# A graph network on one core: where VectorE reads an item's block numbers in the two attention stages

## The chip, the cores and the metric

The kernel runs on one core of one Trainium2 chip. The metric is the device time of one execution in microseconds (us); the kernel before took 4297.36 us (median of 3 runs, 4291.48 to 4302.65). Five engines of the core take part, each with its own instruction stream: PE (TensorE, matrix products), DVE (VectorE), ACT (ScalarE), POOL (GpSimd) and SP (SyncE, which here issues transfers). They meet only through semaphores. An instruction stream holds two kinds of instruction. The ones that touch tiles are executed by the engine itself and show in the trace under the engine's name (DVE). Register arithmetic, loads of a register, waits and branches are executed by the engine's sequencer, and show under its name with a q (DVEq).

## The reference

The reference runs four message-passing layers over one graph of 3125 nodes (128 features each) and 50000 edges, which are sorted by target node, with a residual and a layer norm after each. The change touches the first two, both attention layers. For an edge with source node s and target node d, with one or two heads:

```
e      = leaky_relu(xl[s] + xr[d] (+ edge_weight * We), 0.2)      # slope 0.2
logit  = e @ att
alpha  = softmax of the logits over all edges with the same target d
out[d] = sum over those edges of alpha * xl[s]
```

Layer 0 has two heads and no edge term; layer 1 has one head and the edge term. Layer 2 (three sum-aggregation passes) and layer 3 (a perceptron for each edge) are not touched.

## The kernel before

Nodes are padded to 25 blocks of 128; edges are cut into 98 groups of 512. Because the edges are sorted, a group overlaps few blocks, and the kernel walks over 122 items, an item being a pair (group, block). An attention stage (`gat_edges`, called once with two heads and once with one) does for each item i:

- POOL issues four indirect gathers (L760) of the sources' rows into `gath`, into one of four buffers.
- PE transposes them (L772), ACT copies the result into `vs` (L820), and PE adds the targets' rows by a product with the one-hot matrix `hot_t` (L780, L782).
- DVE, `front`: for each head it adds both parts (L881), then applies the leaky step (L885), which must wait for the add; behind both heads it builds the next item's one-hot `hot_t` (L863).
- PE, `mid`: logits, a product of the leaky rows `lk` with `att_b` (L790).
- DVE, `tail`, for item i-2: rescales and adds that item's result (L917) and its sum of weights (L918) into the accumulators of the block.
- DVE, `mid`: masks the logits and takes their maximum (L894), and updates the running negative maximum (L901, L904, L906).
- ACT exponentiates (L837); PE transposes the weights (L799, in the next item), ACT copies them (L844), and PE multiplies them with the gathered rows (L807, two items later).

The order on an engine is the order in which the code is written: `walk` calls `front(i)`, `tail(i-2)`, `back(i-1)`, `mid(i)` for each engine in turn. Items 0 to 4 and the last are written out; the others run in a hardware loop, four items to a turn. For the loop items the blocks' numbers are not known when the program is built. `read_blocks(i)` (L865 to L873) loads two of them into registers of DVE's sequencer: that of item i, which `mid(i)` uses, and that of item i-2, which `tail(i-2)` uses. It consists of an address calculation, a TENSOR_LOAD of two numbers from `groups_blocks`, and register arithmetic with a range assertion for each. In the kernel before it is called between the first head's add and its leaky step:

```
v.tensor_tensor(vs[:, h, :], V[h], vs[:, h, :], ALU.add).then_inc(v_added, 1)
if h == 0:
    read_blocks(i)
v.wait_ge(v_added, before_h + heads * i + h + 1)
v.scalar_tensor_tensor(lk[:, h, :], vs[:, h, :], 0.2, ...).then_inc(leaked, 1)
```

Of the kernel before, what the change touches and what calls it, by code (L numbers as in the profile page):

```python
# [82 lines left out]
def build(nc, t):  # L83

    with ExitStack() as ctx:
# [93 lines left out]
        def wait(e, s, value):  # L179

            if not (isinstance(value, int) and value <= 0):
                e.wait_ge(s, value)

        def hold(e, *waits):

            waits = [(s, v if isinstance(v, int) else e.snap(e.to_reg(v))) for s, v in waits]
            e.wait_ge(consts_in, 16)
            for s, v in waits:  # L190
                wait(e, s, v)
# [523 lines left out]
        def gat_edges(number, heads, dram, att, with_weight, target, sp_head=None, dve_head=None):  # L715
# [15 lines left out]
            def block_of(e, i):  # L731
                return e.value_load(groups_blocks[0:1, bass.ds(i, 1), 2], min_val=0, max_val=NODE_BLOCKS - 1)

            with nc.Block() as block:
                @block.sync
                def _(sp):
                    def item(i, s, turn, s4, turn4):
                        hold(sp, (hot_t_done, before + i - 1), (negs, before + i - 1))
                        sp.dma_start(rel[:, s, :], rel_rows[bass.ds(i, 1), :].broadcast_to([P, GROUP_EDGES])).then_inc(rel_in[s], 16)
                        if with_weight:  # L740
                            hold(sp, (v_ready, before_h + heads * (i - 1)))
                            sp.dma_start(wrow[:, s, :], weight_rows[bass.ds(i, 1), :]).then_inc(w_in[s], 16)

                    if sp_head is not None:
                        sp_head(sp)
                    if with_weight:
                        sp.wait_ge(weight_stored, 16 * SPLIT * SPLIT)
                    in_order(sp, item, number)
                    if not with_weight:
                        sp.wait_ge(weight_split, 5)  # L750
                        for a in range(SPLIT):
                            for b in range(SPLIT):
                                sp.dma_start(weight_rows[:, SPLIT * a + b, :], weight_parts[a]).then_inc(weight_stored, 16)
# [96 lines left out]
                @block.vector  # L850
                def _(v):
                    if dve_head is not None:
                        dve_head(v)
                    target.vector(v)
                    v.memset(ACC[:, 0:NODE_BLOCKS * width], 0.0)
                    v.memset(zsum[:, :, :], 0.0)
                    v.memset(neg_max[:, :, :], -FLOOR).then_inc(cleared, 1)
                    v.wait_ge(cleared, number + 1)

                    def make_hot_t(i, s, turn):  # L860
                        v.wait_ge(rel_in[s], 16 * (turn + 1))
                        wait(v, v_ready, before_h + heads * (i - 1))
                        v.tensor_scalar(hot_t[:, s, :], rel[:, s, :], row, None, ALU.is_equal).then_inc(hot_t_done, 1)  # L863

                    def read_blocks(i):  # L865


                        if isinstance(i, int) and i < 2:
                            blocks["item"] = block_of(v, i)
                        else:  # L870
                            _, (blocks["item"], blocks["tail"]) = nc.values_load_multi_w_load_instructions(
                                groups_blocks[0:1, bass.ds(i, 1), 2:4], engines=(mybir.EngineType.DVE,),
                                min_val=0, max_val=NODE_BLOCKS - 1)  # L873

                    def front(i, s, turn, s4, turn4):

                        for h in range(heads):
                            wait(v, s_ready, before_h + heads * (i - 1) + h + 1)
                            v.wait_ge(v_ready, before_h + heads * i + h + 1)
                            v.wait_ge(g_copied, before_h + heads * i + h + 1)  # L880
                            v.tensor_tensor(vs[:, h, :], V[h], vs[:, h, :], ALU.add).then_inc(v_added, 1)  # L881
                            if h == 0:
                                read_blocks(i)
                            v.wait_ge(v_added, before_h + heads * i + h + 1)
                            v.scalar_tensor_tensor(lk[:, h, :], vs[:, h, :], 0.2, vs[:, h, :], ALU.mult, ALU.max).then_inc(leaked, 1)  # L885
                        if not (isinstance(i, int) and i == ITEMS - 1):
                            make_hot_t(i + 1, 1 - s, turn + s)

                    def mid(i, s, turn, s4, turn4):
                        b = blocks["item"]  # L890
                        for h in range(heads):
                            hold(v, (negs, before + i + 1), (p_ready, before_h + heads * i),
                                 (s_ready, before_h + heads * i + h + 1))
                            v.tensor_tensor_reduce(out=sm[:, h, :], in0=S[h], in1=neg[:, s, :], scale=1.0, scalar=-4 * MASK,  # L894
                                                   op0=ALU.subtract, op1=ALU.max, accum_out=MI[:, h:h + 1]).then_inc(s_masked, 1)

                        old = neg_max[:, bass.ds(b, 1), 0:heads].rearrange("p a h -> p (a h)")
                        new = NEGM[:, 0:heads]
                        v.wait_ge(s_masked, before_h + heads * (i + 1))
                        wait(v, max_done, before + i)  # L900
                        v.scalar_tensor_tensor(new, MI[:, 0:heads], -1.0, old, ALU.mult, ALU.min).then_inc(neg_max_new, 1)  # L901
                        v.wait_ge(neg_max_new, before + i + 1)
                        wait(v, scl_ready, before + i)
                        v.tensor_tensor(DM[:, 0:heads], new, old, ALU.subtract).then_inc(max_step, 1)  # L904
                        hold(v, (max_step, before + i + 1))
                        v.tensor_copy(old, new).then_inc(max_done, 1)  # L906

                    def tail(i, s, turn, s4, turn4):
                        b = blocks.pop("tail") if "tail" in blocks else block_of(v, i)
                        v.wait_ge(scl_ready, before + i + 1)  # L910
                        v.wait_ge(p_ready, before_h + heads * (i + 1))
                        wait(v, acc_done, before + i)
                        for h in range(heads):
                            v.wait_ge(o_ready, before_h + heads * i + h + 1)
                            a_h = acc[:, bass.ds(b, 1), h, :].rearrange("p a d -> p (a d)")
                            z_h = zsum[:, bass.ds(b, 1), h:h + 1].rearrange("p a h -> p (a h)")
                            v.scalar_tensor_tensor(a_h, a_h, SCL[s][:, h:h + 1], O[h], ALU.mult, ALU.add)  # L917
                            last = v.scalar_tensor_tensor(z_h, z_h, SCL[s][:, h:h + 1], ZI[s][:, h:h + 1], ALU.mult, ALU.add)  # L918
                        last.then_inc(acc_done, 1)

                    blocks = {}
                    make_hot_t(0, 0, number * PAIRS)
                    walk(v, front, mid=mid, tail=tail, layer=number)


# [972 lines left out]
```

## Time and profile before

| | us |
|---|---|
| median of 3 runs | 4297.36 |
| the profiled execution | 4295.06 |
| its span on the core | 4293.3 |
| first attention, first to last add (L881) | 106.2 to 910.8 |
| second attention, first to last add (L881) | 989.8 to 1601.2 |

| engine | busy, us | share of the span |
|---|---|---|
| PE | 3411.3 | 79% |
| DVE | 2638.0 | 61% |
| POOL | 2554.6 | 60% |
| ACT | 1615.8 | 38% |

The shares are means over stages that differ: the sum-aggregation passes and the edge perceptron fill the span after about 1610 us and have other limits. What bears on the change are the two stretches from 106 to about 925 us and from 989 to about 1610 us. Instructions of the sequencers are not counted as busy, so a row of DVE that shows idle time may be one in which DVE's sequencer is at work; the sequencer's own rows (DVEq) have to be asked for by line.

### The profile page before, as it was taken

The numbers are of one execution on the slowest core, as the hardware profiler recorded it, in microseconds if no ns is written. First come the engines' busy times: TensorE is split into PE (matmuls) and PEld (weight loads), VectorE is DVE, ScalarE is ACT, GpSimd is POOL, SyncE is SP. The second block draws the span as 40 slices with busy tenths as digits, with TensorE's granted clock in tenths as the row PEclk, the third lists the DMA queues.
The fourth block names the chain that finished last, engine by engine and source line by source line (L and its number), as shares of the span: only waits on it lengthen the run. The fifth ranks groups of instructions, "written<-read, shape, count | busy, mean of one in ns | idle before, by whom it ended". The sixth has DMA issues, their size and how long they took to land. (4 is left out here: it accounts for less than half of the span.)

```text
span 4293.3 us, 91716 instructions
## 1 busy us (share of the span) xinstructions
PE 3411.3 (79%) x20792; PEld 2646.5 (62%) x20793; DVE 2638.0 (61%) x6163; ACT 1615.8 (38%) x3137; POOL 2554.6 (60%) x2650
## 2 busy tenths in 40 slices
PE   6999999977788774676656566666666999999996
PEld 3777777754555543555545445455544888888894
DVE  5888888875666664343334333343345888888884
ACT  3666666644555553111121111211114333333334
POOL 4555555536777766777757777577772444444430
PEclk7999999988999995555566655555567999999998
DMA  3333333322322221222222222222222333333330
GB/s 118 89 98 100 100 99 99 101 69 63 80 80 81 80 70 57 68 68 68 67 62 68 67 67 68 60 69 69 67 68 73 112 107 107 111 107 107 111 90 15
DMA packets 293250, 349.78 MB, mean 81 GB/s; under 512 B 63536, under 2 KB 236755, under 8 KB 292915
## 3 DMA queue, kind: packets, MB, share of 16 engines
q0 software_dynamic: 98528, 229.12, 18.7%
q1 hardware_dynamic: 140481, 92.05, 7.8%
q10 hardware_dynamic: 54162, 27.77, 2.3%
q8 instruction: 24, 0.39, 0.0%
q14 instruction: 55, 0.45, 0.0%
HBM read 332.61 MB, written 16.07 MB: 81 GB/s over the span
## 5 line engine op out<-in xcount | busy, mean ns | idle before, releaser
L988 POOL DMA_INDIRECT gath<-source_rows_narrow,gine_idx x1176 | 1141.9, 971 | 426.7 <-issue 357.4
L1036 DVE TENSOR_TENSOR vs<-psum,gath 128x512 f32<-128x512 f32 x366 | 252.9, 691 | 802.3 <-SPq L973 673.7
L1142 POOL DMA_INDIRECT gath<-source_rows,idx_all x416 | 429.5, 1032 | 507.6 <-DVE vs L1263 351.9
L1002 PE MATMUL psum<-gine_lin,ea 32*128 32x128 f32 x2928 | 278.7, 468 | 543.2 <-DVE vs L1036 513.6
L760 POOL DMA_INDIRECT gath<-source_rows,idx_all x488 | 463.7, 950 | 378.1 <-PE psum L807 263.2
L760 POOL DMA_INDIRECT gath<-source_rows_narrow,idx_all x488 | 463.4, 950 | 207.1 <-issue 134.8
L1002 PEld LDWEIGHTS psum<-gine_lin,ea 32*128 32x128 f32 x2928 | 177.4, 286 | 642.0 <-DVE vs L1036 574.7
L790 PE MATMUL psum<-lk,att_b 128*128 128x512 f32 x732 | 376.4, 621 | 113.9 <-DVE lk L885 113.2
L807 PEld LDWEIGHTS psum<-gath,pt 128*128 128x128 f32 x2928 | 365.1, 192 | 36.8 <-DVE zsum L918 1.8
L1066 ACT ACTIVATE pm<-vs 128x512 f32<-128x512 f32 x186 | 117.1, 630 | 693.3 <-DVE vs L1036 686.6
L1167 PE MATMUL psum<-weight_all,pm 128*128 128x256 f32 x1664 | 377.2, 380 | 0.0
L1011 PE MATMUL psum<-hot,pm 128*128 128x128 f32 x1488 | 355.9, 414 | 19.9 <-ACT pm L1066 19.0
L807 PE MATMUL psum<-gath,pt 128*128 128x128 f32 x2928 | 366.4, 275 | 0.8 <-ACT pt L844 0.8
L1011 PE MATMUL psum<-lk,sm 128*128 128x128 f32 x1440 | 350.4, 420 | 4.4 <-ACT sm L1066 3.1
L885 DVE SCALAR_TENSOR_TENSOR lk<-vs 128x512 f32<-128x512 f32 x366 | 253.4, 692 | 160.1 <-DVE vs L881 150.9
L1011 PEld LDWEIGHTS psum<-hot,pm 128*128 128x128 f32 x1488 | 305.1, 304 | 63.1 <-DVE ACC L1045 46.8
L1066 ACT ACTIVATE sm<-vs 128x512 f32<-128x512 f32 x180 | 113.4, 630 | 607.9 <-DVE vs L1036 546.0
L1167 PEld LDWEIGHTS psum<-weight_all,pm 128*128 128x128 f32 x1664 | 308.7, 191 | 39.0
L1011 PEld LDWEIGHTS psum<-lk,sm 128*128 128x128 f32 x1440 | 301.4, 310 | 45.1 <-ACT sm L1066 20.8
L820 ACT ACTIVATE vs<-psum 128x512 f32<-128x512 f32 x366 | 205.4, 595 | 290.5 <-PE psum L772 290.5
L844 ACT ACTIVATE pt<-psum 128x512 f32<-128x512 f32 x366 | 205.5, 595 | 270.2 <-PE psum L799 261.0
L894 DVE CUSTOM_DVE_ANT_0 sm<-psum,neg 128x512 f32<-128x512 f32 x366 | 244.8, 686 | 94.2 <-PE psum L790 91.6
(241 smaller groups left out, 6143.6 us busy)
## 6 DMA issues: line engine op xcount, KB each, us to landing
rel<-rel_rows SPq DMA_DIRECT2D x244, 128.0 KB
ea<-in_edge_attr_tiles SPq DMA_DIRECT2D x416, 64.0 KB
ea<-in_edge_attr ACTq DMA_DIRECT2D x366, 64.0 KB
gath<-source_rows_narrow,gine_idx POOLq DMA_INDIRECT x1176
gath<-source_rows,idx_all POOLq DMA_INDIRECT x904
rel<-quad_rel_rows SPq DMA_DIRECT2D x104, 128.0 KB
gath<-source_rows_narrow,idx_all POOLq DMA_INDIRECT x488
source_rows<-ACC SPq DMA_DIRECT2D x12, 512.0 KB, 2.9
```

The costliest lines, as they stand in the source:

```text
L760: pool.indirect_dma_start(out=gath[:, i % 4, j, 0:width], out_offset=None, in_=dram, in_offset=bass.IndirectOffsetOnAxis(ap=idx_all[:, i, ...
L790: e.matmul(S[h], att_b[:, att[h], :], lk[:, h, :], start=True, stop=True).then_inc(s_ready, 1)
L807: last = e.matmul(O[h], pt[:, h, j, :], gath[:, s4, j, h * D:(h + 1) * D], start=(j == 0), stop=(j == SUBS - 1))
L885: v.scalar_tensor_tensor(lk[:, h, :], vs[:, h, :], 0.2, vs[:, h, :], ALU.mult, ALU.max).then_inc(leaked, 1)
L894: v.tensor_tensor_reduce(out=sm[:, h, :], in0=S[h], in1=neg[:, s, :], scale=1.0, scalar=-4 * MASK, op0=ALU.subtract, op1=ALU.max, accum_ou ...
L988: pool.indirect_dma_start(out=ring[:, g % RING, j, :], out_offset=None, in_=table1, in_offset=bass.IndirectOffsetOnAxis(ap=gine_idx[:, g, ...
L1002: last = e.matmul(E[:, j, :], ea[rows, s, :], gine_lin[rows, layer, :], start=True, stop=True)
L1011: last = e.matmul(O[s4], pms[s4][:, j * P:(j + 1) * P], hots[s4][:, j, :], start=(j == 0), stop=(j == SUBS - 1))
L1036: v.tensor_tensor(vs[:, s, :].rearrange("p (j d) -> p j d", j=SUBS), E, ring[:, bass.ds(slot, 1), :, :].rearrange("p a j d -> p (a j) d"), ...
L1066: a.activation(pms[s4], vs[:, s, :], ACT.Relu).then_inc(gi["msg"], 1)
L1142: pool.indirect_dma_start(out=gath[:, q % 4, j, :], out_offset=None, in_=table, in_offset=bass.IndirectOffsetOnAxis(ap=quad_idx[:, q, j:j ...
L1167: last = e.matmul(H2[:, j, :], h1[:, h, j * P:(j + 1) * P], w2[h], start=(h == 0), stop=(h == 1))
```

## The change

`read_blocks(i)` is called behind `make_hot_t(i + 1)`, at the end of `front(i)`, instead of behind the first head's add. Nothing is added or removed.

```
                             v.tensor_tensor(vs[:, h, :], V[h], vs[:, h, :], ALU.add).then_inc(v_added, 1)
-                            if h == 0:
-                                read_blocks(i)
                             v.wait_ge(v_added, before_h + heads * i + h + 1)
                             v.scalar_tensor_tensor(lk[:, h, :], vs[:, h, :], 0.2, vs[:, h, :], ALU.mult, ALU.max).then_inc(leaked, 1)
                         if not (isinstance(i, int) and i == ITEMS - 1):
                             make_hot_t(i + 1, 1 - s, turn + s)
+                        read_blocks(i)
```

DVE, first attention, an item of the loop, before (two heads; TENSOR_LOAD and ISA at L871 are the load and its register arithmetic, ISA at L917 and L918 are register arithmetic for the accumulators' addresses):

```order
L881 TENSOR_TENSOR vs<-psum,vs 128x512
L871 ISA
L871 TENSOR_LOAD groups_blocks
L871 ISA x4
L885 SCALAR_TENSOR_TENSOR lk<-vs 128x512
L879 REGISTER_ALU
L881 TENSOR_TENSOR vs<-psum,vs 128x512
L885 SCALAR_TENSOR_TENSOR lk<-vs 128x512
L861 ISA
L863 TENSOR_SCALAR hot_t<-rel,consts 128x512
L917 ISA
L917 SCALAR_TENSOR_TENSOR ACC<-ACC,factors,psum 128x128
```

The same item after the change (lines behind the edit count one less: L883 is L885 of before, L916 is L917):

```order
L881 TENSOR_TENSOR vs<-psum,vs 128x512
L883 SCALAR_TENSOR_TENSOR lk<-vs 128x512
L879 REGISTER_ALU
L881 TENSOR_TENSOR vs<-psum,vs 128x512
L883 SCALAR_TENSOR_TENSOR lk<-vs 128x512
L861 ISA
L863 TENSOR_SCALAR hot_t<-rel,consts 128x512
L871 ISA
L871 TENSOR_LOAD groups_blocks
L871 ISA x4
L916 ISA
L916 SCALAR_TENSOR_TENSOR ACC<-ACC,factors,psum 128x128
```

The load with its six sequencer instructions has moved past two leaky steps, an add and the one-hot, and now stands directly ahead of the first accumulation of item i-2.

DVE, second attention, an item of the loop, before (one head):

```order
L881 TENSOR_TENSOR vs<-psum,vs 128x512
L871 ISA
L871 TENSOR_LOAD groups_blocks
L871 ISA x4
L885 SCALAR_TENSOR_TENSOR lk<-vs 128x512
L863 TENSOR_SCALAR hot_t<-rel,consts 128x512
L917 ISA
L917 SCALAR_TENSOR_TENSOR ACC<-ACC,factors,psum 128x128
```

And after:

```order
L881 TENSOR_TENSOR vs<-psum,vs 128x512
L883 SCALAR_TENSOR_TENSOR lk<-vs 128x512
L863 TENSOR_SCALAR hot_t<-rel,consts 128x512
L871 ISA
L871 TENSOR_LOAD groups_blocks
L871 ISA x4
L916 ISA
L916 SCALAR_TENSOR_TENSOR ACC<-ACC,factors,psum 128x128
```

Here the load has moved past one leaky step and the one-hot.

## Rows read from the trace of the kernel before

**Rows 1.** Busy time by engine in three stretches (start:end, length, then engines).

```profile
core 0: us, PE busy (x) PEld busy (x) DVE busy (x) ACT busy (x) POOL busy (x), PEclk, DMA share, GB/s
404.06:430.20 26.14, 26.14 (x168) 19.36 (x167) 21.85 (x64) 16.93 (x40) 14.93 (x17) 1.00 0.35 99
214.00:900.00 686.00, 683.32 (x4346) 506.24 (x4345) 566.35 (x1658) 443.04 (x1033) 393.45 (x416) 1.00 0.36 100
1020.00:1580.00 560.00, 445.54 (x2443) 282.12 (x2442) 355.86 (x1109) 300.65 (x666) 421.46 (x445) 1.00 0.30 80
```

**Rows 2.** What DVE waited for, 214 to 900 us: total, times, longest.

```profile
DVE lk L885 <- DVE vs L881: 63.6, 103, 0.6
DVE small L901 <- DVE small L894: 16.1, 103, 0.2
DVE vs L881 <- PE psum L782: 14.3, 26, 0.6
```

**Rows 3.** DVE in order of time, one item: start, duration, instruction, idle before it.

```profile
410.52 0.69 DVE L881 TENSOR_TENSOR vs<-psum,vs 128x512 f32<-128x512 f32 x1
411.83 0.69 DVE L885 SCALAR_TENSOR_TENSOR lk<-vs 128x512 f32<-128x512 f32 x1 [0.62 <-DVE vs L881]
412.44 0.68 DVE L881 TENSOR_TENSOR vs<-psum,vs 128x512 f32<-128x512 f32 x1
413.15 0.69 DVE L885 SCALAR_TENSOR_TENSOR lk<-vs 128x512 f32<-128x512 f32 x1
413.76 0.35 DVE L863 TENSOR_SCALAR hot_t<-rel,consts 128x512 bf16<-128x512 bf16 x1
414.02 0.34 DVE L917 SCALAR_TENSOR_TENSOR ACC<-ACC,factors,psum 128x128 f32 x1
...
414.80 0.69 DVE L894 CUSTOM_DVE_ANT_0 sm<-psum,neg 128x512 f32<-128x512 f32 x1
...
416.95 0.69 DVE L881 TENSOR_TENSOR vs<-psum,vs 128x512 f32<-128x512 f32 x1
```

**Rows 4.** The loop's branch on DVE's sequencer, 403.3 to 404.1 us.

```profile
L227 DVEq COMPARE_BRANCH  x1: 56/56/56, 403.4 to 403.4; - x1
L227 DVEq FUSED_REGOPS  x1: 85/85/85, 403.7 to 403.7; - x1
```

**Rows 5.** DVE's sequencer at L871, same item: ns min/median/max, first and last start.

```profile
L871 DVEq FUSED_REGOPS  x3: 81/197/209, 410.5 to 411.5; - x3
L871 DVEq SEQ_ASSERT  x2: 23/23/23, 411.5 to 411.8; - x2
L871 DVEq TENSOR_LOAD <-groups_blocks x1: 525/525/525, 410.7 to 410.7; - x1
```

**Rows 6.** DVE's sequencer, same item, last row before and first behind the leaky step.

```profile
L880 DVEq EVENT_SEMAPHORE  x1: 21/21/21, 412.0 to 412.0; - x1
...
L182 DVEq EVENT_SEMAPHORE  x1: 21/21/21, 413.2 to 413.2; - x1
```

**Rows 7.** Register arithmetic for L917 in two items, and L917 in the first.

```profile
L917 DVEq FUSED_REGOPS  x2: 57/60/64, 413.4 to 413.7; - x2
...
L917 DVEq FUSED_REGOPS  x2: 57/61/65, 407.2 to 407.6; - x2
...
407.57 0.33 DVE L917 SCALAR_TENSOR_TENSOR ACC<-ACC,factors,psum 128x128 f32 x1
```

**Rows 8.** The very last item: a load of one number directly ahead of L917.

```profile
L732 DVEq TENSOR_LOAD <-groups_blocks x1: 316/316/316, 1605.8 to 1605.8; - x1
...
1606.73 0.35 DVE L917 SCALAR_TENSOR_TENSOR ACC<-ACC,factors,psum 128x128 f32 x1 [0.78 <-ACT factors L840]
```

**Rows 9.** Second attention: one item on DVE.

```profile
1304.33 0.69 DVE L881 TENSOR_TENSOR vs<-psum,vs 128x512 f32<-128x512 f32 x1
1305.65 0.69 DVE L885 SCALAR_TENSOR_TENSOR lk<-vs 128x512 f32<-128x512 f32 x1 [0.63 <-DVE vs L881]
...
1306.52 0.34 DVE L917 SCALAR_TENSOR_TENSOR ACC<-ACC,factors,psum 128x128 f32 x1
...
1307.70 0.69 DVE L894 CUSTOM_DVE_ANT_0 sm<-psum,neg 128x512 f32<-128x512 f32 x1 [0.71 <-PE psum L790]
...
1309.19 0.69 DVE L881 TENSOR_TENSOR vs<-psum,vs 128x512 f32<-128x512 f32 x1
```

**Rows 10.** What POOL waited for, 1020 to 1580 us.

```profile
POOL gath L760 <- issue: 122.9, 402, 0.4
POOL gath L760 <- PE psum L807: 15.9, 43, 0.5
```

More of the change, by code:

```diff
@@ L881, in front @@
                             v.tensor_tensor(vs[:, h, :], V[h], vs[:, h, :], ALU.add).then_inc(v_added, 1)
-                            if h == 0:
-                                read_blocks(i)
                             v.wait_ge(v_added, before_h + heads * i + h + 1)
@@ L887, in front @@
                             make_hot_t(i + 1, 1 - s, turn + s)
+                        read_blocks(i)
                     def mid(i, s, turn, s4, turn4):
```

## The prediction

> **What bounds the kernel now.** I read the page's parts 1 and 2 first, to find the attention stages, then the busy time by stretch, then what DVE and POOL waited for, then DVE in order of time with its sequencer's rows.
>
> In the first attention both PE and DVE look full: PE is busy in 683.3 of 686.0 us, DVE in 566.4 [rows 1]. PE's figure says little, since the ends of matmuls are modelled. DVE's waits say more: of its 119.6 us of idle time, 63.6 are the gap between the first head's add and its leaky step (103 times, 0.62 each), 16.1 the wait of L901 for its own engine's L894, and only 14.3 name another engine, PE, 26 times [rows 2]. In the item shown nothing on DVE waits for another engine from one add to the next, and it takes 416.95 - 410.52 = 6.43 us [rows 3]. The 26 waits named PE come once in a loop turn of four items, where DVE's own sequencer is branching: the compare at 403.4, the first arithmetic behind it at 403.7, the add at 404.06 [rows 1, 4]. So I read the first attention as one closed chain on DVE and its sequencer; a turn of four items takes 430.4 - 404.06 = about 26.3 us, 6.6 per item. Whatever lengthens that chain lengthens the kernel 122 times.
>
> The second attention is another case. POOL's busy time of 421.5 us [rows 1], its pauses of 122.9 between one gather and the next (402, 0.31 each) and its 15.9 of waits for PE [rows 10] make 560.3 of 560 us: POOL has no other idle time. Of the 15.9, 43 x 0.31 = 13.2 would be a pause anyway, so 2.7 us can be won there, 3 over the whole stage.
>
> **What the change removes.** The gap between add and leaky step is the load. Its six sequencer instructions take 81 + 525 + 209 + 23 + 197 + 23 = 1058 ns, and the rows run from 410.5 to 411.8, so about 0.2 us lies between them [rows 5]; with the pause behind the last I take 1.27 us. The add covers 0.69 of it. What is left is the 0.62 of idle time; behind the second head's add, where no load stands, the leaky step follows after 413.15 - 412.44 - 0.68 = 0.03 [rows 3]. Moving the load saves 0.62 - 0.03 = 0.58 us per item, on the chain.
>
> **What it adds.** The question is what covers the 1.27 us in the new place. The engine's work ahead of L917 there is the second leaky step and the one-hot: L917 starts 414.02 - 413.15 = 0.87 after the leaky step. But the sequencer cannot start before the leaky step does. Its last row before is at 412.0; the next is at 413.2, when the leaky step, whose semaphore comes from the add, has just been let go [rows 3, 6]. So while an instruction waits for its semaphore, the sequencer behind it stands, and the 0.87 must also hold all that it does today. It finishes L917's arithmetic at 413.4 + 0.06, which by L917's start leaves a lead of 0.5 us; in the item where it does most, at 407.2 + 0.07, with L917 at 407.57, a lead of 0.3 [rows 3, 7]. I take the middle, 0.41. With 0.05 for handing L917 over after its arithmetic (1.27 + 0.05 - 0.41), L917 comes 0.91 us later than today, counted from the leaky step.
>
> The kernel shows such a place already: in its very last item a load of one number (316 ns against 525) stands directly ahead of L917, with nothing behind which to hide, and DVE stands idle for 0.78 [rows 8]. That bounds the price from a neighbouring case; the two-number load has one arithmetic and one assertion more and the longer load, so 0.9 with 0.41 of cover is of the same size.
>
> Behind L917 the sequencer has no lead left. Up to the mask L894 it has eight or so instructions to do, and the engine needs 414.80 - 414.02 = 0.78 [rows 3]; I put the sequencer's need at 0.85 (an estimate from the durations in [rows 7] with pauses), so 0.07 more. Nothing else takes the delay up: in the item shown the mask does not wait for PE [rows 3].
>
> Net, first attention: 0.91 + 0.07 - 0.58 = 0.40 us per item, times 122 = 49 us. The earlier leaky step lets PE start L790 earlier, but PE's result is not what DVE waits for, so nothing is won. The one-hot, and with it the next transfer of SP, come 0.58 earlier relative to the add; both have a whole item of time. ACT's exponentials, PE's transposes and the gathers follow DVE's slower beat.
>
> Second attention: here the mask waits 0.71 for PE's logits [rows 9], and these come 0.6 earlier with the leaky step. By the same count the sequencer reaches the mask not before about 2.3 to 2.5 us after the leaky step, against 1307.70 - 1305.65 = 2.05 today: it loses 0.25 to 0.5 of the 0.6, and DVE's item shrinks from 4.86 (1309.19 - 1304.33) to some 4.6 or 4.7. POOL needs 4 x (0.947 + 0.31) = 5.0 per item (421.46 / 445 = 0.947) [rows 1, 10], so only the 3 us above are won.
>
> The sum on the profiled execution: 4295.06 + 49 - 3 = 4341. The median of the runs lies 2.3 above that execution, so I forecast 4343 us.
>
> For the range: the lead differs by item, 0.3 to 0.5, and the sequencer's need up to the mask can be nothing or 0.15 more. That makes 0.82 to 1.17 of delay, 0.24 to 0.59 net, 29 to 72 us, so 4323 to 4366 with the second attention and the median.
>
> **A rule against this.** The item shows the sequencer standing from 412.0 to 413.2 behind an instruction that waits [rows 6]. The Trainium skill (Perfetto Trace Analysis, section Per-instruction lifecycle, on DVE instructions) says otherwise: the instruction goes into a wait queue, and the sequencer is free for the next before the semaphores are satisfied. The same skill (Advanced Engine Details and Errata, section Engine Queue Depths) gives VectorE eight places. By that rule the load would run under the second head's add and be done when L917 is due. The rows of this case disagree, but it is a rival, below.
>
> **The rivals.**
>
> *The load is hidden in its new place, and the kernel gets faster.* If the sequencer ran ahead past the waiting leaky step, it would start at 412.0 [rows 6] and be done with the load at 413.3, ahead of L917 at 414.02. Then 0.58 x 122 = 71 us leave DVE's chain, less what PE takes back, which has 2.7 us of 686 idle by its modelled rows [rows 1]. Between a win of 71 and none: 4226 to 4297; nearer to PE's row, 4285 or so. It decides where the sequencer's first row of the load lies: before the second leaky step's start or behind it. Against it stands the item shown, where 1.1 us without a sequencer row end exactly with the leaky step's start. Chance 0.07; I give 0.03 of that to no measurable change.
>
> *PE's beat returns.* If the 26 waits at the loop's turn are PE's and not the branch's, a slower DVE finds PE's result ready there: 14.3 / 26 = 0.55 per turn [rows 2], 0.14 per item, 17 us less over 122 items: 4326. For it: the profile names PE. Against it: the branch rows [rows 4], and the same gap in the second attention, where POOL sets the beat. Chance 0.12.
>
> *The delay has cover that I don't see*, such as a load that runs while the engine's queue is full, and takes back all but 0.1 us of the net per item: within 12 us of now, say 4305. Chance 0.07.
>
> *The change does nothing of the kind*, because the program is ordered otherwise than written: the order of DVE's instructions shows the load moved in every loop item, so less than 0.01.
>
> **Numbers.** My forecast, 4343, has 0.74. About 0.3%, 13 us, is what a measurement of this kernel can tell from no change. Slower by more: 0.74 + 0.12 and half of the third rival, 0.89 rounded down. Within: 0.03 and the other half, 0.07 rounded up. Faster: 0.04. The range, 4320 to 4366, holds my own cases and PE's beat (4326), 0.86 together.
>
> **What would show it.** In the changed trace the gap ahead of the first leaky step falls from 0.62 to about 0.03, and one of about 0.9 stands ahead of L916 (L917 of before), in all loop items of both stages; the first sequencer row of the load follows the last leaky step's start by about 0.2. The first attention's item grows from 6.6 to 7.0, and the second's stays at 5.0, with POOL's waits for PE nearly gone. I am wrong if the load's rows lie ahead of the second leaky step's start, if no gap stands ahead of L916, or if the first attention's item stays under 6.7.

## The result, and the profile after

The changed kernel takes 4342.83 us (median of 5 runs, 4338.41 to 4347.6), the kernel before 4297.36 (5 runs, 4291.48 to 4302.65): a ratio of 1.0106, with a 95% interval from 1.0095 to 1.0117. It is slower by about 45 us, and the forecast was 4343. The profiled execution of after takes 4338.41 us, 43.4 more than that of before.

By stage, from the first add of L881 to the last in the two profiled executions:

| | before, us | after, us | difference | forecast |
|---|---|---|---|---|
| first attention | 804.6 | 844.4 | +39.8 | +49 |
| one loop turn in it (four items, median) | 26.34 | 27.90 | +1.56 | +1.60 |
| second attention | 611.5 | 615.6 | +4.1 | -3 |
| one loop turn in it (mean of 29) | 20.20 | 20.33 | +0.13 | about -0.1 |

The forecast's time came true, but with two terms off in opposite directions: 9 us too much in the first attention, 7 too little in the second. The first comes from outside the steady beat. Among the 121 intervals from an item's first add to the next item's, two stand out in before, the second with 8.58 and the last but one with 10.93 us; in after the same two take 6.88 and 8.33, which is 4.3 us back, and three near the start don't change. The other 116 grew by 44.7 us together, 0.39 each.

How much of these 4.3 us the change gave is not shown, since the two intervals differ among runs of the same code. In e2 and e9 below, whose first attention is that of before, the two take 19.1 and 17.7 us together (19.5 in before); in e1 and e3, which have the load in a late place, 14.6 and 17.1 (15.2 in after). In the longer of the two a single load is slow. The load's rows over the whole kernel (ns min/median/max), before:

```profile
L871 DVEq TENSOR_LOAD <-groups_blocks x240: 520/524/4124, 120.5 to 1601.3; - x120
```

and after:

```profile
L871 DVEq TENSOR_LOAD <-groups_blocks x240: 520/524/1605, 121.8 to 1646.4; - x120
```

The slowest lies at 891.3 us in before and at 937.1 in after, in that interval. Why it is slow there stays open.

An item of after to set beside [rows 3], in DVE's order of time (start, duration, instruction, idle before it):

```profile
404.63 0.69 DVE L881 TENSOR_TENSOR vs<-psum,vs 128x512 f32<-128x512 f32 x1
405.36 0.69 DVE L883 SCALAR_TENSOR_TENSOR lk<-vs 128x512 f32<-128x512 f32 x1
405.97 0.68 DVE L881 TENSOR_TENSOR vs<-psum,vs 128x512 f32<-128x512 f32 x1
406.69 0.69 DVE L883 SCALAR_TENSOR_TENSOR lk<-vs 128x512 f32<-128x512 f32 x1
407.30 0.35 DVE L863 TENSOR_SCALAR hot_t<-rel,consts 128x512 bf16<-128x512 bf16 x1
408.48 0.35 DVE L916 SCALAR_TENSOR_TENSOR ACC<-ACC,factors,psum 128x128 f32 x1 [0.83 <-issue]
...
409.32 0.69 DVE L893 CUSTOM_DVE_ANT_0 sm<-psum,neg 128x512 f32<-128x512 f32 x1
...
411.45 0.69 DVE L881 TENSOR_TENSOR vs<-psum,vs 128x512 f32<-128x512 f32 x1
```

Read it against [rows 3] step by step. From the first add to its leaky step: 0.73 us, 1.31 before, so 0.58 less. From the second leaky step to L916 (L917 of before): 1.79, 0.87 before, so 0.92 more. From there to the mask: 0.84, 0.78 before. The whole item: 6.82, 6.43 before. The two items don't have the same place in the loop turn: that of [rows 3] is the turn's second, this one the third. By place, first to fourth, the item grew by 0.54, 0.29, 0.40 and 0.31 us (medians). In the mean of the loop's items the steps are 0.58 less, 0.92 more and 0.09 more. The load's own rows on DVE's sequencer in that item (ns min/median/max, first and last start), which answer to [rows 5]:

```profile
L871 DVEq FUSED_REGOPS  x3: 75/197/209, 406.9 to 407.9; - x3
L871 DVEq TENSOR_LOAD <-groups_blocks x1: 525/525/525, 407.0 to 407.0; - x1
L871 DVEq SEQ_ASSERT  x2: 23/28/33, 407.8 to 408.1; - x2
```

They begin 0.2 us behind the second leaky step's start (406.69) and end at 408.1, while the engine has been idle since the one-hot's end at 407.65. The engine's waits over the stage say the same of all items (total, times, longest; answers to [rows 2]):

```profile
DVE ACC L916 <- issue: 82.4, 98, 1.0
DVE small L900 <- DVE small L893: 15.5, 99, 0.2
DVE vs L881 <- issue: 13.7, 25, 0.6
```

The 63.6 us between add and leaky step are gone; 82.4 us stand ahead of L916 instead, 0.84 each. The gap at the loop's turn is as long as before, 0.55 each, but its releaser is no longer PE. The profile names nobody who is waited for there, so it is put down to the branch ([rows 4] shows it in the same place).

Busy time in the two stages (start:end, length, then each engine; answers to [rows 1], the second shifted by 40 us since the stage comes later):

```profile
core 0: us, PE busy (x) PEld busy (x) DVE busy (x) ACT busy (x) POOL busy (x), PEclk, DMA share, GB/s
214.00:900.00 686.00, 672.03 (x4085) 475.81 (x4131) 550.15 (x1576) 432.09 (x983) 391.55 (x394) 1.00 0.35 94
1060.00:1620.00 560.00, 460.87 (x2401) 272.32 (x2428) 366.11 (x1104) 298.95 (x663) 424.99 (x442) 1.00 0.32 79
```

In the first stage every engine does less in the same time, DVE by 1658 to 1576 instructions: one chain got longer, and all followed it. The granted clock is full (1.00, the level of 2.4 GHz) as before. In the second stage POOL is busier, 425.0 us for 442 gathers against 421.5 for 445, and its waits (answer to [rows 10]) show why it doesn't gain:

```profile
POOL gath L760 <- issue: 129.0, 423, 0.3
POOL gath L760 <- PE psum L807: 6.3, 19, 0.5
```

The waits for PE fell from 15.9 to 6.3, as forecast. But POOL still fills the stretch, and each gather takes longer. That is the term that failed, and the last experiments are about it.

### The profile page after: what moved, and what is told of

Read it like the earlier page. It is cut to its first block and busy times, and to the rows that moved or that the text cites. A ratio compares the mean times of both kernels' runs of the same rounds, so it can differ in the third digit from the quotient of the medians.

```text
span 4336.6 us, 91624 instructions
## 1 busy us (share of the span) xinstructions
PE 3464.0 (80%) x20700; PEld 2641.2 (61%) x20793; DVE 2667.7 (62%) x6163; ACT 1629.7 (38%) x3137; POOL 2585.0 (60%) x2650
## 3 DMA queue, kind: packets, MB, share of 16 engines
q0 software_dynamic: 98528, 229.12, 19.1%
## 5 line engine op out<-in xcount | busy, mean ns | idle before, releaser
L1141 POOL DMA_INDIRECT gath<-source_rows,idx_all x416 | 429.2, 1032 | 507.3 <-DVE vs L1262 351.8
L760 POOL DMA_INDIRECT gath<-source_rows,idx_all x488 | 485.2, 994 | 398.3 <-PE psum L807 283.6
L760 POOL DMA_INDIRECT gath<-source_rows_narrow,idx_all x488 | 470.4, 964 | 203.4 <-issue 142.1
L790 PE MATMUL psum<-lk,att_b 128*128 128x512 f32 x732 | 398.9, 633 | 37.8 <-DVE lk L883 36.0
L1010 PE MATMUL psum<-hot,pm 128*128 128x128 f32 x1488 | 359.3, 417 | 19.5 <-ACT pm L1065 18.5
L837 ACT ACTIVATE pm<-sm,small 128x512 f32<-128x512 f32 x366 | 262.6, 718 | 138.3 <-DVE small L900 134.3
L881 DVE TENSOR_TENSOR vs<-psum,vs 128x512 f32<-128x512 f32 x366 | 252.2, 689 | 75.6 <-PE psum L782 56.0
```

The lines of the kernel that those rows point to most:

```text
L760: pool.indirect_dma_start(out=gath[:, i % 4, j, 0:width], out_offset=None, in_=dram, in_offset=bass.IndirectOffsetOnAxis(ap=idx_all[:, i, ...
L790: e.matmul(S[h], att_b[:, att[h], :], lk[:, h, :], start=True, stop=True).then_inc(s_ready, 1)
L837: a.activation(pm[:, h, :], sm[:, h, :], ACT.Exp, bias=NEGM[:, h:h + 1], accum_out=ZI[s][:, h:h + 1]).then_inc(p_ready, 1)
L1010: last = e.matmul(O[s4], pms[s4][:, j * P:(j + 1) * P], hots[s4][:, j, :], start=(j == 0), stop=(j == SUBS - 1))
L1141: pool.indirect_dma_start(out=gath[:, q % 4, j, :], out_offset=None, in_=table, in_offset=bass.IndirectOffsetOnAxis(ap=quad_idx[:, q, j:j ...
```

## The experiments

All were timed beside the kernel before. Its median was 4296.21 us beside e1 to e4, 4293.81 beside e5 to e8 and 4293.69 beside e9 and e10; most expectations reckon from 4297, so a total is best read by its ratio. A turn is a loop turn of four items (median), as above; "first" and "second attention" are the times from its first add to its last in the profiled execution.

**One attention at a time.** If the terms add up, the first attention carries nearly all.

```
e1: in the head loop:    if h == 0 and heads == 1: read_blocks(i)
    behind the one-hot:  if heads == 2: read_blocks(i)
e2: the reverse (heads == 2 in the old place, heads == 1 in the new)
```

> The load is moved in the first attention alone; the second keeps it between add and leaky step. My theory (the delay arises on DVE's sequencer ahead of L917 in the first attention, +39 us there by the changed trace): 4297 + 39 = 4336 us, and the second stage as in the kernel before, 611 us from first to last add. Rival (the two stages share the loss, or the loss is a general slowing of the gathers): clearly under 4325.

> The load is moved in the second attention alone. By the prediction (POOL sets the beat, 3 us to win): 4294 us. By the changed trace, where the second stage is 4 us longer and some gathers take 1.0 to 1.1 us instead of 0.95: 4301 us. If the second stage is bound by DVE after all: under 4280 or over 4310.

Measured: e1 4337.35 us, ratio 1.0099 (1.0083 to 1.0114), turn in the first attention 27.91, second attention 611.3 us; e2 4299.01, 1.0008 (0.9999 to 1.0017), second attention 617.9 us. The ratios add up to the change's. Of its 1.06%, 0.99 come from the first attention. Moving the load in the second alone saves nothing: the 3 us of gain that the prediction put there are not there.

**Does the sequencer pass a waiting instruction?** The load goes ahead of the one-hot, directly behind the second leaky step.

```
-                        if not (isinstance(i, int) and i == ITEMS - 1):
+                        read_blocks(i)
+                        if not (isinstance(i, int) and i == ITEMS - 1):
                             make_hot_t(i + 1, 1 - s, turn + s)
-                        read_blocks(i)
```

> As the change, but the load stands ahead of the next item's one-hot instead of behind it, in both stages. My theory (what counts is that nothing long enough stands between the last leaky step and L917 to hide the load): the first attention's item again 6.9 to 7.0 us, 4335 to 4345 us. Rival (the price comes from the load standing behind the one-hot): under 4320. On the side: if gathers are slowed by the one-hot with DVE idle behind it, the long gathers vanish and the second stage is some 7 us shorter than in the changed kernel.

Measured: 4336.15 us, 1.0098 (1.0083 to 1.0114), turn 27.92. The sequencer's last row before the leaky step and the load's rows:

```profile
L880 DVEq EVENT_SEMAPHORE  x1: 21/21/21, 406.0 to 406.0; - x1
...
L871 DVEq FUSED_REGOPS  x3: 81/197/209, 407.2 to 408.2; - x3
```

And the engine in the same stretch:

```profile
407.22 0.69 DVE L883 SCALAR_TENSOR_TENSOR lk<-vs 128x512 f32<-128x512 f32 x1
408.71 0.35 DVE L863 TENSOR_SCALAR hot_t<-rel,consts 128x512 bf16<-128x512 bf16 x1 [0.79 <-issue]
409.04 0.35 DVE L916 SCALAR_TENSOR_TENSOR ACC<-ACC,factors,psum 128x128 f32 x1
```

Nothing but the leaky step stands between 406.0 and the load, and yet the load begins at 407.2, with the leaky step. So the sequencer stands behind an instruction whose semaphore is unmet, for 1.2 us here, and the rule that it is free for the next one (the Trainium skill, Perfetto Trace Analysis, section Per-instruction lifecycle) doesn't hold in this place. The gap went to the one-hot, since that is now behind the load, with about the same length (0.79 us here) and the same price by the turn. The guess on the side came out in part: the second attention takes 612.4 us, 3.2 less than in after and not 7, and the long gathers became fewer but did not vanish (27 against 70, counted below).

**What would the hidden load be worth?** Three kernels take the load's wait out of the first attention: one number behind each add (e4), no load at all (e5, which leaves out the reading of each item's numbers: one fixed number, read once ahead of the stage, serves all items, so its results are not the layer's), and the whole load behind the second add (e6).

```
e4:  if heads == 1: read_blocks(i)
     elif h == 0: blocks["item"] = block_of(v, i)
     elif not (isinstance(i, int) and i < 2):
         blocks["tail"] = v.value_load(groups_blocks[0:1, bass.ds(i, 1), 3], ...)
e5:  if h == 0 and heads == 1: read_blocks(i)
     elif h == 0: blocks["item"] = blocks["tail"] = fixed
     ahead of the stage:  if heads == 2: fixed = block_of(v, 0)
e6:  if h == heads - 1: read_blocks(i)      # both attentions; one head: as before
```

> First attention alone: the load of two numbers is split; item i's number is loaded behind the first head's add, item i-2's behind the second head's add, where the sequencer of before stands for 1.1 us. The second attention as before. My theory (DVE's sequencer chain is the bound): the gap behind the first add falls from 0.62 to about 0.1 and the one behind the second stays at 0.03, 0.5 us per item, 61 us: 4236 us, if nothing else takes over. Rival (PE, busy in 683 of 686 us, is the bound as well): 4285 to 4297 us.

> First attention alone, and part of the computation is left out: no item's block numbers are read; one number, read once ahead of the stage, serves all items (so every item's result goes to one block). The second attention as before. My theory now, from the split load's trace: PE's own beat lies just under DVE's, at about 26.2 us for a loop turn of four items against 26.34, so taking the load away altogether gives 26.0 to 26.2 and 4287 to 4293 us. Rival (PE had room, and the split load missed its gain for another reason, such as the slowed gathers): DVE's chain loses 0.6 per item, a turn of about 23.9, 4297 - 74 = 4223 us.

> First attention alone: the whole load of two numbers stands behind the second head's add instead of the first's; the second attention as before. My theory (DVE's sequencer stands still only behind an instruction whose semaphore is not there, not behind one that merely queues for the engine): the load's first row lies 0.2 to 0.3 us after the first leaky step's start, well ahead of the second add's, and the gap ahead of the second leaky step is 0.25 to 0.3 instead of 0.62: DVE's item is 0.3 shorter, PE then sets the beat, a turn of 26.2, 4289 to 4297 us. Rival (the sequencer stands behind any instruction that has not begun): the load's first row follows the second add's start, the gap is 0.62 again, a turn of 26.34, 4297 us.

Measured:

| | us | ratio (95%) | first attention, us | turn | second attention, us |
|---|---|---|---|---|---|
| e4 | 4297.29 | 1.0006 (0.9997 to 1.0015) | 795.6 | 26.18 | 615.9 |
| e5 | 4302.06 | 1.002 (1.001 to 1.003) | 796.9 | 26.18 | 623.5 |
| e6 | 4286.37 | 0.9985 (0.9975 to 0.9994) | 795.8 | 26.18 | 611.8 |

Here my theory of DVE's chain fell in part. In e4 I had expected it to give back all that the load cost, 4236 us. It gave a turn of 26.18, 0.16 under before; so did e5, which has no load at all. The rival that I had put beside it, PE as a bound of its own, was the right one. What DVE waits for from 214 to 850 us (total, times, longest), in e4:

```profile
DVE sm L898 <- PE psum L790: 35.1, 146, 0.3
DVE small L905 <- DVE small L898: 15.2, 97, 0.2
```

in e5:

```profile
DVE sm L896 <- PE psum L790: 53.0, 170, 0.5
```

and in e6:

```profile
DVE sm L894 <- PE psum L790: 28.2, 145, 0.3
DVE lk L885 <- DVE vs L881: 19.5, 97, 0.3
```

The mask waits for PE's logits, which stand in no wait of [rows 2]. PE for its part waits for nobody: its list of waits from 214 to 850 us is empty in e4, e5 and e6. So 26.18 is PE's own beat, and it lies only 0.04 us per item (0.16 / 4) under the kernel before. The change was as one-sided as it could be: there was next to nothing to win by taking the load off DVE's chain, and what was put on it counted nearly in full (0.92 + 0.09 - 0.58 = 0.43 us by the steps, 0.39 by the item).

e6 also sharpens what the sequencer does. Its rows for the load,

```profile
L871 DVEq FUSED_REGOPS  x3: 81/197/209, 405.7 to 406.7; - x3
```

and the engine around them:

```profile
405.50 0.69 DVE L885 SCALAR_TENSOR_TENSOR lk<-vs 128x512 f32<-128x512 f32 x1
406.11 0.68 DVE L881 TENSOR_TENSOR vs<-psum,vs 128x512 f32<-128x512 f32 x1
406.96 0.69 DVE L885 SCALAR_TENSOR_TENSOR lk<-vs 128x512 f32<-128x512 f32 x1 [0.17 <-DVE vs L881]
```

The load stands behind the second add in the program, and starts at 405.7, ahead of that add's own start at 406.11. The add's semaphores were met and it only queued for the engine: such an instruction the sequencer does pass. From 405.7 on it has the rest of the first leaky step and the whole add as cover, and of the load's 1.27 us only 0.17 show here, and 0.20 in the mean of the stretch (19.5 / 97).

The totals of e4 and e5 don't follow their first attentions. Both hold the kernel before's second attention unchanged, and it took 615.9 and 623.5 us instead of 611.5. In e4 the stages behind it, unchanged too, took 6.6 us more than in before (2698.6 against 2692.0 from the last add to the end). So e5's 4302 lies over the 4287 to 4293 expected, though its turn came out as expected. e6's 4286 lies under its 4289 to 4297 by 2.6 us, less than the 3.5 that the kernel before took less beside it than 4297.

**Is the price the load's length?** The load twice in the new place (e7), and a shorter load, without the range checks on its two numbers, in the new place (e8) and in the old (e10), all in the first attention alone.

```
e7:  e1, but behind the one-hot:  if heads == 2: read_blocks(i); read_blocks(i)
e8:  e1, and in the load:  skip_runtime_bounds_check_because=... if heads == 2 else None
e10: the kernel before, with the same edit of the load
```

> As the change in the first attention, but the load is done twice in its new place; the second attention as before. My theory (nothing is left there to hide it): each item 1.27 us longer, a turn of 27.9 + 5.1 = 33.0 us, 4337 + 155 = 4492 us. Rival (part of a load runs beside something else, or PE's or ACT's work takes over): a turn under 32, under 4450 us.

> As the change in the first attention, but the loaded numbers are not checked against their range: the two assertions and the register arithmetic for them go, the load proper and its address stay; the second attention as before. My theory (the price is the length of the sequencer's work, whatever it does): the load falls from 1.27 to about 0.7 us, the gap ahead of L917 of before from 0.8 to about 0.3, DVE's item is 0.2 shorter than in the kernel before, and PE sets the beat: a turn of 26.2 to 26.4, 4290 to 4299 us. Rival (what costs is the register load itself, 0.525 us, in that place): the gap stays over 0.6 and the time over 4325 us.

> The kernel before with the load in its old place, between the first add and the leaky step, but in the first attention without the range checks. My theory (a load of 0.7 us hides under the add of 0.69 as well as in the new place): the gap ahead of the first leaky step falls from 0.62 to about 0.1, PE sets the beat with a turn of 26.2, and the time is that of the kernel without checks in the new place, 4284 us, give or take 5. Rival (the new place is the better one once the load is short): 4290 to 4297.

Measured: e7 4493.07 us, 1.0467 (1.0449 to 1.0484), turn 32.42; e8 4283.76, 0.9975 (0.9966 to 0.9985), turn 26.18; e10 4283.08, 0.9973 (0.9964 to 0.9983), turn 26.18. e8 is 6 us under its 4290 to 4299; 3.5 of these lie in the kernel before, which took 4293.81 beside it and not 4297. DVE's waits in the first attention, 214 to 850 us, in e7:

```profile
DVE ACC L920 <- issue: 154.0, 78, 2.1
```

in e8:

```profile
DVE ACC L920 <- issue: 21.5, 73, 0.3
DVE sm L897 <- PE psum L790: 7.8, 49, 0.2
```

in e10:

```profile
DVE sm L895 <- PE psum L790: 40.3, 146, 0.4
```

With the load twice the gap is 154.0 / 78 = 1.97 us, 1.13 more than once. The total came out as expected, but by luck, since the turn didn't: 33.0 was expected, 32.42 came. Against e1 the first attention is 136.8 us longer, where 155 had been expected; the rest came from unchanged code, 12.3 us in the second attention (623.6 against 611.3) and 5.7 behind it.

Without the range checks, what is left of the load in e8 is

```profile
L871 DVEq FUSED_REGOPS  x1: 75/75/75, 405.1 to 405.1; - x1
L871 DVEq TENSOR_LOAD <-groups_blocks x1: 526/526/526, 405.2 to 405.2; - x1
```

and the gap ahead of L916 (L920 there) falls from 0.84 to 0.29 where the row above counts one, in 73 items, and to 0.25 in the mean of all the loop's items: by about 0.6 us. The turn then stands at PE's 26.18, and no place is better than another: in e10 the first add covers the short load wholly.

```profile
407.22 0.69 DVE L882 TENSOR_TENSOR vs<-psum,vs 128x512 f32<-128x512 f32 x1
407.95 0.69 DVE L886 SCALAR_TENSOR_TENSOR lk<-vs 128x512 f32<-128x512 f32 x1
```

These two, 0.25 and 0.27% faster than before, are the fastest kernels of the study.

**Why do the gathers get longer?** POOL's groups at L760 in 560 us of the second attention (count, busy and mean ns of one, idle before and what ended it). Before:

```profile
L760 POOL DMA_INDIRECT gath<-source_rows_narrow,idx_all x445 | 422.1, 949 | 138.8 <-issue 122.9 <-PE psum L807 15.9
```

After:

```profile
L760 POOL DMA_INDIRECT gath<-source_rows_narrow,idx_all x442 | 426.1, 964 | 135.3 <-issue 129.0 <-PE psum L807 6.3
```

e7, with the code of before in this stage:

```profile
L760 POOL DMA_INDIRECT gath<-source_rows_narrow,idx_all x435 | 427.2, 982 | 132.8 <-issue 128.6 <-PE psum L807 4.3
```

e10, with the short load only in the first attention:

```profile
L760 POOL DMA_INDIRECT gath<-source_rows_narrow,idx_all x446 | 421.9, 946 | 139.4 <-issue 124.3 <-PE psum L807 15.1
```

From 949 to 964 ns, times 488 gathers, makes 7 us: the +4 in place of the -3. The mean rises by single gathers, and one of after shows it beside DVE:

```profile
1320.99 0.69 DVE L883 SCALAR_TENSOR_TENSOR lk<-vs 128x512 f32<-128x512 f32 x1
1321.39 1.11 POOL L760 DMA_INDIRECT gath<-source_rows_narrow,idx_all  x1 [0.32 <-PE psum L807]
1321.60 0.35 DVE L863 TENSOR_SCALAR hot_t<-rel,consts 128x512 bf16<-128x512 bf16 x1
1322.81 0.95 POOL L760 DMA_INDIRECT gath<-source_rows_narrow,idx_all  x1 [0.30 <-issue]
```

The first gather starts under a leaky step that ends at 1321.68, 0.29 us later, and takes 1.11, which is 0.16 over the next one's 0.95: the time from 0.13 us behind the gather's start to the leaky step's end. That holds throughout these traces. In those of before, after, e1 to e8 and e10 there are 1420 gathers of both attentions with a leaky step running 0.13 us behind their start. In 1124 of them the leaky step began at least 0.045 us ahead of the gather, and every one of these is lengthened to its end, within 0.02 us; the other 296, in which the leaky step began later or behind the gather, are not lengthened (0.01 at most). Both figures, 0.13 and 0.045, were fitted to these traces. e9, which was not among them, agrees: 29 gathers lengthened to the leaky step's end, 25 not, within 0.005 us. So who starts first decides. A one-hot does the same from a lead of about 0.085 us on, within 0.01 us. An add or a mask, which have an operand in PSUM, lengthens no gather (0.014 us at most, counted in before, after, e2, e5, e7 and e9). In the steady turns of the second attention 3 of 417 gathers are long (by over 0.02 us) in before, 70 of 415 in after, 27 in e3. The change let DVE's leaky steps come 0.6 us earlier there, and of the gathers with a leaky step running 0.13 us behind their start, 171 of 171 met one that had begun ahead of them in after, and 10 of 46 in before (both attentions).

That is the form of a rule in the Trainium skill (SBUF — State Buffer, section Who interferes with whom): a DVE instruction with two inputs in SBUF (against a GpSimd instruction that reads SBUF), or one in a two-port mode, contends with GpSimd for a pair of ports; whoever issues first has the pair for the whole instruction, and the other is blocked. The leaky step takes both inputs from SBUF, and where it is first the gather is held to its end: there the rows agree. Where the gather is first they agree only in part: leaky steps that begin while a gather of 0.95 us is running take 0.69 to 0.70 us like any other (455 of them in before and after), so the gather doesn't block them over its whole length. Ports themselves show in no row. The last experiment tried to take the one-hot out of it by a stride, so that it leaves its quicker form.

```
 make_hot_t, one head, with e2 (two heads: every = lambda x: x):
+    every = lambda x: x.rearrange("p (a b) -> p b a", b=2)
-    v.tensor_scalar(hot_t[:, s, :], rel[:, s, :], row, None, ALU.is_equal)...
+    v.tensor_scalar(every(hot_t[:, s, :]), every(rel[:, s, :]), row, None, ALU.is_equal)...
```

> The load moved in the second attention alone, and there the one-hot is written and read with a stride of two, element by element the same values. By the traces so far a gather is lengthened when VectorE, 0.13 us after the gather's start, is in a leaky step or in the one-hot, by the time to that instruction's end; adds and masks, which read a PSUM operand, do not lengthen it. Theory A (the one-hot does it by the fast form that takes 0.35 us for 512 bf16): with a stride it takes about 0.69, and no gather is lengthened by the one-hot any more; those that meet a leaky step still are. The time is 4294 to 4301. Theory B (any instruction from SBUF to SBUF does it): gathers that meet the longer one-hot are lengthened by up to 0.55 us, and the second stage grows by 2 to 8 us, 4300 to 4307.

Measured: 4301.42 us, 1.0021 (1.0012 to 1.0031), second attention 619.2 us. A strided one-hot and the gather that met it:

```profile
1317.79 0.50 DVE L864 TENSOR_SCALAR hot_t<-rel,consts 128x512 bf16<-128x512 bf16 x1
1317.87 1.21 POOL L760 DMA_INDIRECT gath<-source_rows_narrow,idx_all  x1 [0.30 <-issue]
```

The one-hot takes 0.50 instead of 0.35 us, and the gather that starts 0.08 us behind it takes 0.26 more than 0.95; to the one-hot's end at 1318.29 there are 0.29 from 0.13 us behind the gather's start. So it is with all gathers ahead of which a strided one-hot began by 0.085 us or more: they are lengthened to within 0.04 us of its end. That is theory B's sign, and the total lies in B's range, just above A's. But A is not refuted by it. A had expected 0.69 us of a one-hot without its quicker form, which is also what the leaky step takes for as many elements; 0.50 lies between, so the stride may have left the one-hot in some quicker form. What stays open is whether such a form does it or one of the operands: the tile, or the number of each partition that it compares with.

## Why the prediction was right, and where it was wrong

- **The saved gap** (0.62 to 0.03, 0.58 saved): measured as medians 0.616 to 0.034 in the first attention and 0.622 to 0.034 in the second. Right.
- **The sequencer doesn't run ahead of the waiting leaky step**: the load's first row was to follow the leaky step's start by 0.2 us, and does in both stages (406.9 behind 406.69; 1321.2 behind 1320.99). e3 shows it apart from the one-hot. The rival that hides the load is refuted as to place; as to price it was well put: kernels in which little or nothing of the load shows (e6, e8, e10) took 4283 to 4286 us, 7 to 11 under the kernel before beside them; the text has 4285, which is 12 under. Its other end, 4226, can't be had, because PE's beat is 0.04 us away.
- **The delay ahead of L916** (0.91 later): measured 0.92 in the mean of the loop's items. The middle of the lead, 0.41, was a choice between 0.3 and 0.5, and by place in the turn the delay does range from 0.80 to 1.02 us (medians), where these two leads would give 0.82 and 1.02.
- **The sequencer's need up to the mask** (0.07 more): 0.09 in the mean of the loop's items. Right.
- **The neighbouring case**, the last item's idle 0.78: the profile puts it down to ACT's factors (L840) in [rows 8]. They end at 1606.44 us and the load's own instructions at 1606.41, so it doesn't show the price of a load alone. The sum doesn't rest on it.
- **Net, times 122 = 49**: 0.39 per item is right, 122 is not. Two long intervals outside the beat became shorter by 4.3 us, not all of it shown to be the change's doing, and three near the start stayed as they were, which left 40.
- **"so only the 3 us above are won"**, the second attention: this step failed. The waits for PE shrank as forecast, POOL did stay the bound, but its gather was taken as a constant of 0.947 us. It took 964 ns in the mean of the stretch, since more gathers start behind a leaky step or a one-hot, and the stage became 4 us longer. e2, which has only this half, shows it alone: no gain, 617.9 us.
- **PE's beat returns** (4326): the 0.55 at the loop's turn were PE's by name only. In after they remain, put down to no engine, so the branch it was.
- **One closed chain on DVE**: right for the delay and short by half a sentence. A second chain, PE's, is as long but for 0.04 us. The row for it was there (PE busy 26.14 of 26.14 us, [rows 1]), and the prediction set it aside as saying little. A forecast of a gain by the same reasoning would have been wrong by far, as e4's expectation was.

The errors of 9 and 7 us nearly cancelled, and what they left, 2 us, was made up by the runs' median, which lies 4.4 above the profiled execution in after where the forecast added 2.3. That 4342.83 came so near 4343 is luck. By its steps alone the forecast is good to about 10 us, not to 1.

## What to carry to other kernels

Work on an engine's sequencer is free only where the sequencer has idle time while the engine has work queued: behind an instruction that merely queues (e6: 0.20 us show of 1.27 in the mean), not behind one that waits for its semaphore (0.84 us of idle time show in the first attention, 0.89 in the second). Shortening such work, here by dropping range checks that take nearly half of it, can make its place indifferent (e8 and e10). Before a gain is forecast for a chain without waits, look how far the next engine's beat is below it; by take-away (e5) that was 0.04 us here. PE's busy row of before pointed at it, and its size showed only in the experiment.

## What the runs showed of the hardware that was not expected

- A gather on POOL is lengthened to the end of a leaky step of DVE that began at least 0.045 us ahead of it (1124 of 1124 such gathers in eleven traces, by up to 0.52 us). The second attention's unchanged code took 610.2 us (e8, e10) to 623.6 (e7) in different kernels, in step with the mean gather of the stretch, 946 ns (e10) to 982 (e7). That is 13 us, about as much as the forecast took for the least that a measurement can tell. 36 ns times 488 gathers are 17.6 us, so the gathers are long enough to account for it. What sets how POOL and DVE come to lie against each other in a run was not shown. The comparison of two kernels here has to be made by stage.
- The range checks of a load of two numbers (two arithmetic operations of 197 and 209 ns, two assertions, the pauses) cost about 0.6 us of its 1.27 by the gap of e8 (0.84 to 0.25), somewhat more than the load of the numbers itself (525 ns).
- An instruction that queues for DVE lets the sequencer pass, and one with an unmet semaphore stops it (405.7 against 406.11 in e6; 407.2 against 407.22 in e3).
